# Places of the scatter steps read as 32-bit words, two steps to a read, and a one-hot ring of 24 rows, in a two-layer relational graph convolution

## The edit

The places of a step become two 32-bit words, and one read brings those of two steps, so a quad takes two reads of four words where it took one read of eight 16-bit words; both are now read at the head of the quad, where the one before was read behind the second matmul of the quad ahead. The relations of four tiles, until now four digits of one word that were shifted and masked, become four words of weight offsets. VectorE's two numbers of a unit are packed into one word for two units. The one-hot ring grows from 12 to 24 rows; 16 of them lie where `dT` lies, so the third quad of each layer waits for the end of the products.

```diff
+LOAD = 2
+LOADS = -(-STEPS // LOAD)
-O_RING = 12
+O_RING = 24
+O_OWN = 8
-        dT = sb("dT", [P, 2, GROUP])
+        one_hot = sb("one_hot", [P, O_OWN + 2 * K, P])
+        dT = one_hot[:, O_OWN:, :].rearrange("p (a k) n -> p a (k n)", a=2)
-        one_hot = sb("one_hot", [P, O_RING, P])
-        rels = sb("rels", [1, TILES // HT], I32)
-        step_at = sb("step_at", [1, STEPS, 2], I16)
+        rels = sb("rels", [1, TILES], I32)
+        step_at = sb("step_at", [1, LOADS * LOAD, 2], I32)
+        hold = spare(2 * ((UNITS + 1) // 2)).rearrange("p (w u) -> p w u", w=2)
...
-            def one_hots(layer, q):
+            def one_hots(layer, q, word):
                 if q % 3 == 0:
                     u = q // 3 if layer == 0 else UNITS - 1 - q // 3
-                    need, clear = ((need_up, clear_up), (need_down, clear_down))[layer]
-                    groups = dve.value_load(need[0:1, u:u + 1], min_val=1, max_val=AG)
-                    fours = dve.value_load(clear[0:1, u:u + 1], min_val=1, max_val=BANKS)
-                    dve.wait_ge(S["ready"][layer], groups)
+                    if word is None or u % 2 == layer:
+                        word = dve.value_load(hold[0:1, layer, u // 2:u // 2 + 1], min_val=0, max_val=(1 << 31) - 1)
+                    held = word >> (16 * (u % 2))
+                    dve.wait_ge(S["ready"][layer], held & 255)
                     alone(dve, S["dve_ticks"])
-                    dve.wait_ge(S["clear"][layer], fours)
+                    dve.wait_ge(S["clear"][layer], (held >> 8) & 255)
                     alone(dve, S["dve_ticks"])
-                wait(dve, S["added"][layer], q - 2)
+                if q == O_OWN // 4:
+                    for h in range(2):
+                        dve.wait_ge(S[("M", "M2")[layer]][h], len((ITEMS1, ITEMS2)[layer]))
+                wait(dve, S["added"][layer], q - O_RING // 4 + 1)
...
             def edge_rels(e):
-                return [pe.value_load(rels[0:1, 2 * e + h:2 * e + h + 1], min_val=0, max_val=16 ** HT - 1)
-                        for h in range(2)]
+                return [nc.values_load_multi_w_load_instructions(
+                    rels[0:1, K * e + HT * h:K * e + HT * h + HT], engines=[mybir.EngineType.PE], min_val=0,
+                    max_val=(R - 1) * C, skip_runtime_bounds_check_because="relations below R")[1] for h in range(2)]
...
-                        weights = w_all[:, bass.ds(((rel[h] >> (4 * k)) & 15) * C + w, C)]
+                        weights = w_all[:, bass.ds(rel[h][k] + w, C)]
...
-            def places_of(layer, q):
-                sq = q if layer == 0 else QUADS - 1 - q
+            def places_of(u):
                 _, at = nc.values_load_multi_w_load_instructions(
-                    step_at[0:1, 4 * sq:4 * sq + 4, :].rearrange("p s v -> p (s v)"), engines=[mybir.EngineType.PE],
-                    min_val=0, max_val=(4 * RING - 1) * C, skip_runtime_bounds_check_because="places modulo 32")
+                    step_at[0:1, LOAD * u:LOAD * u + LOAD, :].rearrange("p s v -> p (s v)"),
+                    engines=[mybir.EngineType.PE], min_val=0, max_val=(4 * RING - 1) * C,
+                    skip_runtime_bounds_check_because="places modulo 32")
                 return at
             def adds(layer):
-                after = places_of(layer, 0)
                 for q in range(QUADS):
-                    at = after
+                    at, u = {}, None
+                    for _, _, step in quad_steps(layer, q):
+                        if step // LOAD != u:
+                            u = step // LOAD
+                            at[u] = places_of(u)
                     pe.wait_ge(S["hot"][layer], q + 1)
-                    for n, (k, b, step) in enumerate(quad_steps(layer, q)):
-                        v = 2 * (step % 4)
-                        ins = T.matmul(sums[:, bass.ds(at[v + 1], C)], one_hot[:, b, :], eg_flat[:, bass.ds(at[v], C)],
+                    for k, b, step in quad_steps(layer, q):
+                        v = 2 * (step % LOAD)
+                        t, to = at[step // LOAD][v:v + 2]
+                        ins = T.matmul(sums[:, bass.ds(to, C)], one_hot[:, b, :], eg_flat[:, bass.ds(t, C)],
                                        start=False, stop=False, skip_group_check=True)
-                        if n == 1 and q + 1 < QUADS:
-                            after = places_of(layer, q + 1)
                     ins.then_inc(S["added"][layer], 1)
```

More of the change, by code:

```diff
@@ L228, in build @@
         ends_row = carve(NT)
-        rel_c, shift4, packed, packed_f = carve(TILES), carve(TILES), carve(TILES), carve(TILES // HT)
+        rel_c = carve(TILES)
         exists, power, two = carve(LAST), carve(LAST), carve(2)
+        need_up, need_down, clear_up, clear_down = (carve(UNITS, I32) for _ in range(4))
+        unit_two = carve(2 * (UNITS + 1), I32).rearrange("p (w u) -> p w u", w=2)
         again = Arena(cand_words)
@@ L243, in build, with spare @@
         near, inv = sb("near", [P, STEPS]), sb("inv", [P, STEPS])
-        rels = sb("rels", [1, TILES // HT], I32)
-        starts = sb("starts", [1, 2], I32)
-        step_at = sb("step_at", [1, STEPS, 2], I16)
[L248 to L251, removed]
+        spares = Arena(w_all, 2 * R * C + 4 * C)
+        def spare(n):
+            return spares.carve(n, I32)[0:1]
+        starts = spare(2)
+        rels = sb("rels", [1, TILES], I32)
+        step_at = sb("step_at", [1, LOADS * LOAD, 2], I32)
+        hold = spare(2 * ((UNITS + 1) // 2)).rearrange("p (w u) -> p w u", w=2)
+        done_at = spare(2 * ((BANKS + 1) // 3)).rearrange("p (w u) -> p w u", w=2)
+        free_up, free_down = spare(AG - 1), spare(AG - 1)
         st = sb("st", [P, K, 6])
@@ L808, in tile_relations @@
                     V.memset(power[o, k:k + 1], float(1 << k))
-                for k in range(HT):
-                    V.memset(shift4[o].rearrange("p (g k) -> p g k", k=HT)[:, :, k], float(16 ** k))
                 own.done(V.tensor_scalar(rel_c[o], t_no[o, 1:], n_incl[o, 0:1], None, ALU.is_ge))
@@ L815, in tile_relations @@
                 own.done(V.tensor_scalar(rel_c[o], rel_c[o], float(R - 1), None, ALU.min))
-                V.tensor_tensor(packed[o], rel_c[o], shift4[o], ALU.mult)
+                V.tensor_scalar(rels[:, :], rel_c[o], float(C), None, ALU.mult)
                 own.done(V.tensor_reduce(two[o, 1:2], exists[o], axis=AX.X, op=ALU.add))
                 own.done(V.tensor_tensor(exists[o], exists[o], power[o], ALU.mult))
-                V.tensor_reduce(packed_f[o], packed[o].rearrange("p (g k) -> p g k", k=HT), axis=AX.X, op=ALU.add)
                 own.done(V.tensor_reduce(two[o, 0:1], exists[o], axis=AX.X, op=ALU.add))
-                V.tensor_copy(rels[:, :], packed_f[o])
                 V.tensor_copy(starts[:, :], two[o]).then_inc(S["rels_made"], 1)
@@ L907, in step_places @@
                 own.done(V.tensor_copy(row_c[o], row_b[o]))
-                V.tensor_scalar(step_at[:, :, 0], row_c[o], float(C), None, ALU.mult)
+                V.tensor_scalar(step_at[:, 0:STEPS, 0], row_c[o], float(C), None, ALU.mult)
                 own.done(V.tensor_copy(row_b[o], b_of[o]))
@@ L911, in step_places @@
                 own.done(V.tensor_copy(row_c[o], row_b[o]))
[L912 to L923, removed]
@@ L924, in step_places @@
-                V.tensor_scalar(clear_up[:, :], clear_up[:, :], 1.0, None, ALU.add)
-                own.done(V.tensor_scalar(clear_down[:, :], clear_down[:, :], -1.0, float(BANKS), ALU.mult, ALU.add))
+                V.tensor_scalar(step_at[:, 0:STEPS, 1], row_c[o], float(C), None, ALU.mult)
+                V.tensor_copy(need_up[o], units(row_a)[:, :, 11])
+                V.tensor_copy(need_down[o], units(row_a)[:, :, 0])
+                V.tensor_copy(clear_up[o], units(b_of)[:, :, 11])
+                own.done(V.tensor_copy(clear_down[o], units(b_of)[:, :, 0]))
@@ new lines, in step_places @@
+                V.tensor_scalar(need_up[o], need_up[o], 3, None, ALU.logical_shift_right)
+                V.tensor_scalar(need_down[o], need_down[o], 3, None, ALU.logical_shift_right)
+                V.tensor_scalar(clear_up[o], clear_up[o], 2, None, ALU.logical_shift_right)
+                own.done(V.tensor_scalar(clear_down[o], clear_down[o], 2, None, ALU.logical_shift_right))
+                V.tensor_scalar(need_up[o], need_up[o], 1.0, None, ALU.add)
+                V.tensor_scalar(need_down[o], need_down[o], -1.0, float(AG), ALU.mult, ALU.add)
@@ new lines, in step_places @@
+                V.tensor_scalar(clear_up[o], clear_up[o], 256.0, 256.0, ALU.mult, ALU.add)
+                V.tensor_scalar(clear_down[o], clear_down[o], -256.0, 256.0 * BANKS, ALU.mult, ALU.add)
+                own.done(V.memset(unit_two[o], 0))
+                V.tensor_tensor(unit_two[o, 0, 0:UNITS], need_up[o], clear_up[o], ALU.add)
+                own.done(V.tensor_tensor(unit_two[o, 1, 0:UNITS], need_down[o], clear_down[o], ALU.add))
```

(14 more changed lines are left out.)

## What the kernel has to compute

```python
def _rgcn_layer(x, src, dst, edge_type, w_rel, root, bias):
    N = x.shape[0]                                   # 50000 nodes, 128 channels, 25000 edges, 10 relations
    seg = dst * NUM_REL + edge_type
    xs = x[src]
    sums = jax.ops.segment_sum(xs, seg, num_segments=N * NUM_REL)
    cnt = jax.ops.segment_sum(jnp.ones(seg.shape, x.dtype), seg, num_segments=N * NUM_REL)
    mean = (sums / jnp.maximum(cnt, 1.0)[:, None]).reshape(N, NUM_REL, -1)
    return jnp.einsum('nrd,rdo->no', mean, w_rel) + x @ root + bias

edge_type = argmax(edge_attr_42[:, 16:-16], axis=1)
h = jnp.maximum(_layernorm(x, axis=-1), 0.0)
h = jax.nn.relu(_rgcn_layer(h, src, dst, edge_type, w_rel1, root1, b1))
out = x + _rgcn_layer(h, src, dst, edge_type, w_rel2, root2, b2)
```

## Baseline

| what | value |
|---|---|
| median of three runs | 1662.07 us (1659.86 to 1662.27) |
| the profiled execution | 1661.63 us, its span 1659.6 us |
| PE busy | 1167.2 us (70%) |
| DVE, ACT, POOL busy | 894.0, 709.7, 824.0 us |
| scatter matmuls (L1317) busy | 565.6 us, idle before them 279.0 us, of it 266.8 us "issue" |
| one-hots (L1000) busy | 328.5 us |
| gathers of the scatter stages (L567, from slots) busy | 373.2 us |
| product matmuls (L1197) busy | 368.0 us, idle before them 87.6 us |
| chain of waits that ended last | PE 37%, issue 19%, POOL 8%, DMA 5% |

### Its profile

One profiled execution on the slowest core, in us unless ns is written; L12 is line 12 of the kernel. 1 busy time (PEld: TensorE's weight loads), 2 busy tenths in 40 slices (PEclk: granted clock), 3 DMA queues, 4 the chain that ended last, 5 costly groups with the idle time before them and its releaser, 6 DMA issues.

```text
span 1659.6 us, 25553 instructions
## 1 busy us (share of the span) xinstructions
PE 1167.2 (70%) x6406; PEld 1015.1 (61%) x6406; DVE 894.0 (54%) x3216; ACT 709.7 (43%) x1773; POOL 824.0 (50%) x810
## 2 busy tenths in 40 slices
PE   0595777777796666676667788887766666666666
PEld 0364666777775655566556788777745555555555
DVE  6998999777744333433433565554423333333332
ACT  0595867999983222222222333332312222222221
POOL 0305887777155444353530777777447344443420
PEclk9997978999996555555665899988975555555565
DMA  7002666765433444332321666799825555333322
GB/s 190 20 1 77 181 180 199 243 196 172 136 108 118 153 153 153 117 99 92 98 87 73 190 204 202 219 311 303 277 86 163 149 143 149 103 97 92 90 76 76
DMA packets 211312, 239.58 MB, mean 144 GB/s; under 512 B 19120, under 2 KB 173162, under 8 KB 210922
## 3 DMA queue, kind: packets, MB, share of 16 engines
q1 hardware_dynamic: 185832, 185.99, 35.2%
q0 software_dynamic: 25344, 51.96, 12.5%
HBM read 139.20 MB, written 98.68 MB: 143 GB/s over the span
## 4 chain that ended last, share of the span: by engine, by line
PE 37%; issue 19%; POOL 8%; DMA 5%; DVE 0%; SPq 0%; ACT 0%; ACTq 0%; DVEq 0%; POOLq 0%
PE sums L1317 34%; POOL eg L567 8%; DMA xr<-pre 4%; PE sums L1197 2%; PE sums L1183 1%; DVE outr L1030 0%; DMA eg<-pre,src_pre 0%; DMA slots<-outr 0%; DMA pre<-acc 0%; SPq L370 0%; SPq L484 0%; DVE one_hot L1000 0%; ACT dT L1151 0%; ACT acc L1131 0%; DVE outr L1028 0%
## 5 line engine op out<-in xcount | busy, mean ns | idle before, releaser
L1317 PE MATMUL sums<-eg,one_hot 128*128 x2344 | 565.6, 417 | 279.0 <-issue 266.8
L1317 PEld LDWEIGHTS sums<-eg,one_hot 128*128 128x128 f32 x2344 | 487.5, 308 | 358.3 <-issue 358.3
L1000 DVE TENSOR_SCALAR one_hot<-n_no,near,inv 128x128 f32<-128x128 f32 x1172 | 328.5, 354 | 529.5 <-PE sums L1317 490.4
L567 POOL DMA_INDIRECT eg<-slots,place x392 | 373.2, 952 | 479.9 <-PE sums L1317 286.2
L1197 PE MATMUL sums<-w_all,dT 128*128 128x128 f32 (+1 forms) x2400 | 368.0, 307 | 87.6 <-ACT outr L1079 39.2
L1197 PEld LDWEIGHTS sums<-w_all,dT 128*128 128x128 f32 x2400 | 331.7, 205 | 120.1 <-issue 105.3
L1131 ACT ACTIVATE acc<-sums 128x512 f32<-128x512 f32 x196 | 117.0, 597 | 592.3 <-PE sums L1317 592.3
L567 POOL DMA_INDIRECT eg<-in_x,src_all x200 | 223.0, 1115 | 134.7 <-DVE src_all L743 70.6
L567 POOL DMA_INDIRECT eg<-pre,src_pre x200 | 208.6, 1043 | 115.4 <-issue 60.1
L1151 ACT ACTIVATE dT<-sums,b1c 128x512 f32<-128x512 f32 x150 | 95.6, 684 | 201.0 <-PE sums L1183 200.9
L1121 ACT ACTIVATE sums<-acc 128x512 f32<-128x512 f32 x196 | 116.7, 600 | 41.8 <-PE sums L1297 14.5
(11 more groups left out here) (198 smaller groups left out, 754.4 us busy)
## 6 DMA issues: line engine op xcount, KB each, us to landing
xr<-in_x SPq DMA_DIRECT2D x96, 512.0 KB, 5.0
slots<-outr SPq DMA_DIRECT2D x52, 512.0 KB, 3.3
pre<-acc SPq DMA_DIRECT2D x49, 512.0 KB, 2.9
out_rows<-acc SPq DMA_DIRECT2D x48, 512.0 KB, 3.3
pre<-outr SPq DMA_DIRECT2D x19, 512.0 KB, 3.7
acc<-pre SPq DMA_DIRECT2D x19, 512.0 KB, 5.3
xr<-pre SPq DMA_DIRECT2D x19, 512.0 KB, 7.8
spill<-outr SPq DMA_DIRECT2D x19, 512.0 KB, 4.9
```

The source lines that it names most:

```text
L567: pool.indirect_dma_start(eg[:, e % 4, k, :], None, table, bass.IndirectOffsetOnAxis(ap=rows[:, K * e + k:K * e + k + 1], axis=0)).then_in ...
L1000: ins = V.tensor_scalar(one_hot[:, b, :], n_no[:, :], near[:, step:step + 1], inv[:, step:step + 1], ALU.is_equal, ALU.mult)
L1317: ins = T.matmul(sums[:, bass.ds(at[v + 1], C)], one_hot[:, b, :], eg_flat[:, bass.ds(at[v], C)], start=False, stop=False, skip_group_chec ...
```

## Timing with the edit

The edit saved 21.4% of the run time.

The kernel after takes 1305.76 us by the median (1303.41 to 1313.56, four runs), against 1662.17 us before in the same rounds: a ratio of 0.7863, with a 95% interval from 0.7826 to 0.79. It is 356 us faster; 1495 us was forecast, and no time under 1465 us was in the range.

A forecast was written before the change was run, and what follows sets the result against it. The prediction took TensorE's queue, through its load of places, to bound the scatter stages. It forecast 90 us less a layer, 180 in all, minus some 15 us for long gaps: 1495 us, between 1465 and 1665.

The forecast's parts named there:

- TensorE's queue, not its array, bounded the scatter stages: Two scatter stages, 419 and 420 us: each quad's load of eight 16-bit words, 1.92 us, makes the usual quad 2.54 us.
- Two loads of four whole words cost well under 1.4 us: Scatter quad: four whole words cost not much more than one, 0.30 us; under 1.4 us together, the array bounds.
- The price behind it: Loads of places in the scatter stages: eight half words are cut out singly at 0.24 us each.
- The rival: Scatter loads cost 0.24 us for each register, whatever the width; kernel about 1685 us; 0.19 for slower.
- The array then bounds a quad at 2.07 us, and little more is lost to the clock: Scatter stages: quad about 2.1 to 2.2 us; granted clock, 0.57 to 0.60, already near its lower level.
- VectorE, ScalarE and GpSimd stay below: Scatter stages: DVE, ACT and POOL, busy 164, 117 and 175 us at most, do not become the bound.
- forecast 316 us a layer: A layer's scatter: 147 quads x 2.15 us, plus some 12 us at its start, against 419 us.
- the 15 for long gaps that stay: Scatter stages: some 15 us taken off the 180 us gain, for long gaps between quads that remain.
- The small parts: Ring of 24 adds nothing by itself; relations' words and VectorE's single load bring a few us at most.

## Looking back

### Why the prediction was wrong in its size

*TensorE's queue, not its array, bounded the scatter stages.* Right, and it is the main cause of the outcome: each quad of four steps waited for one load of eight 16-bit words into registers, 1.92 us of a usual 2.54. With that load alone put back into the kernel after, the kernel took 1674.9 us; with the reading of the places alone changed in the kernel before, it took 1312.8 us, against 1662 before and 1305.8 after. The trace of before holds the same in small, in PE's timeline shortly after the first scatter stage began:

```profile
506.67 1.81 PE L1317 MATMUL sums<-eg,one_hot 128*128 x8 [0.43 <-issue]
509.24 1.15 PE L1317 MATMUL sums<-eg,one_hot 128*128 x8 [0.76 <-issue]
511.88 2.07 PE L1317 MATMUL sums<-eg,one_hot 128*128 x8 [1.49 <-issue]
```

The quad at 509.24 us ran at the upper clock level in 1.15 us, and the next still came 2.64 us behind it. An engine whose pitch doesn't follow its own speed is not the bound.

*Two loads of four whole words cost well under 1.4 us.* Right: 2 x 0.33 us. The price behind it, about 0.24 us for each half word, held too: from four to eight it is 0.234 us for each half word and 0.065 us for each whole one. How the queue reads them no run shows. The rival, the same price for each register whatever its width, and 1685 us, fell with the first load of the kernel after. Its 0.99 us for four registers is more than 0.24 x 4 = 0.96; it is what a straight line from 0.30 us for one to 1.92 for eight gives, and four half words took 0.984 us, in a kernel of 1697.5 us. The Trainium skill, page DMA: Bandwidth & Descriptors, section Latency and other measured facts, gives `tensor_load` a floor of about 600 ns; the loads here, from a row on the chip into TensorE's registers, took 330 ns for four words, and the measurement decides.

*The array then bounds a quad at 2.07 us, and little more is lost to the clock.* This is the step that failed. The 2.07 us were read at the lower clock level, 1.2 GHz, and carried over as if the level were a property of the stage. But in the kernel before the array stood idle between quads that came every 2.54 us; once they came one close behind the other, the granted clock stood at 0.97 and 0.94, the quad took 1.15 us and its usual pitch fell to 1.31. That the distance of the quads and not the slow load had set the clock is shown by the run that kept the quick loads and slowed VectorE: with quads every 2.56 us the clock was 0.60 and most quads took 2 us again. The Trainium skill, page TensorE: Matmul & The Clock Gate, section What's actually happening, says that "the default state is throttled, and activity releases the throttle"; the trace agrees, with a clock near the upper level where the quads stand close and near the lower where they stand apart. Nor does the array set the pitch of a quad now: it idles 0.15 to 0.18 us even between quads that follow at once, and two loads of 0.33 us with the queue's other 0.6 us, an estimate from the 2.54 us before less the load of 1.92, make nearly the 1.31.

*VectorE, ScalarE and GpSimd stay below.* Right against the forecast 316 us a layer, wrong for GpSimd in what came. The busy times were compared, 164, 117 and 175 us; but GpSimd's gathers have 0.30 us between them even with a buffer free: 1.25 us each, 245 us in a layer. That is what the chain of waits in the stages of 244 and 255 us mostly consists of now. It is a floor read from the trace; no run made the gathers faster or fewer. TensorE's own pace stands close below it, 225 us for 147 quads at the 1.53 us that one took while its one-hots were ready.

The sum, put right: two scatter stages were to take 2 x 328 + 15 = 671 us, the 15 for long gaps that stay, and took 244 + 255 = 499. That is 172 of the 189 us that the forecast missed; 9 us are the product stage's, and the remaining 8 us are spread. The long gaps did stay in part: at about every third quad a load is still stretched, to up to 1.27 us in place of 0.33. The small parts were sized rightly: the ring, VectorE's load and the relations' words are worth 7 us together by the medians.

### What to carry to other kernels

When a queue is the bound, price each of its instructions from the trace, register loads too: they aren't counted as busy and show only as "issue" idle time. Keep the values that TensorE's queue, the one measured here, fetches as whole 32-bit words side by side in one row, even where they would fit into 16 bits. When idle time is about to go from TensorE, work out its floor at the upper clock level as well; and take another engine's floor from its pitch, gap included, not from its busy time. Where the profile names an engine as the releaser, look whether that engine was ahead and waiting itself; then it was something else, here a load.

### What the runs showed of the hardware

A load into TensorE's registers costs 0.984 us for four 16-bit words and 1.920 us for eight, 0.330 us for four 32-bit words and 0.591 us for eight. Packing to save bytes made it three times as dear. And two kernels with nearly the same usual pitch of quads, 2.54 us by slow loads and 2.56 us by slow one-hots, had the same granted clock, 0.60, in their first scatter stages; with a usual pitch of 2.64 us it was 0.52, and with 1.31 us 0.97, at PE busy shares of 71% and 74%.
